# A graph network's second pass: indirect gathers that add onto the edge attributes in place of an addition on VectorE

## The chip, the cores and the metric

The kernel runs on one core of one Trainium2 chip. The core has five engines with an instruction stream each: TensorE (in the profile PE for products and PEld for weight loads), VectorE (DVE), ScalarE (ACT), GpSimd (POOL) and SyncE (SP). They share the on-chip memories SBUF (128 partitions) and PSUM, and wait for each other by semaphores. Data from and to device memory (DRAM) is moved by 16 DMA engines, which carry out transfers that SP, ACT or POOL issue. The metric is the device time of one execution in microseconds.

## The reference

Four graph layers run one after the other over 12,500 nodes of 64 features and 200,000 edges, each followed by a residual and a layer norm. The change concerns the sum over edges of the second:

```python
def _L1_gnn_ref(x, edge_index, edge_attr, W1, b1, W2, b2):
    src, dst = edge_index[0], edge_index[1]
    msg = jax.nn.relu(x[src] + edge_attr)
    agg = jax.ops.segment_sum(msg, dst, num_segments=x.shape[0])
    h = x + agg
    h = jax.nn.relu(h @ W1 + b1)
    return h @ W2 + b2
...
x = _layernorm(x + _L0_gnn_ref(...))   # sum of weight * x[src] by dst
x = _layernorm(x + _L1_gnn_ref(...))   # above
x = _layernorm(x + _L2_gnn_ref(...))   # sum of x[src] by dst, batch norm
x = _layernorm(x + _L3_gnn_ref(...))   # attention over 8 relations
```

Edges come sorted by `dst`.

## The kernel before

The edges are padded to 196 groups (`G`) of 1,024: 128 partitions times `S` = 8 edges. Four passes over the edges (0 to 3) belong to the four layers, and between them dense stages work on 14 blocks of 896 nodes (`NB`, `BC`). A fifth run over the edges, without gathers by index, closes the attention layer.

A pass goes through its groups in 49 rounds (`IT`) of 4 slots (`Q`); group g uses slot q = g mod 4 of the buffers `idx` (source indices), `gat` (gathered rows) and `ea` (edge attributes). In pass 1 each engine runs its own loop over the groups:

- SP (lines 373 to 382) loads indices and attributes of the first four groups, and then of group g + 4 as soon as `s_free[q]` says that slot q is free (`refill`, line 283, and the load behind it, line 381).
- POOL (`gather_pass`, line 480) waits for the slot's indices and for `s_free[q]`, then issues 8 indirect DMAs (line 486). Each takes one index from each of 128 partitions and fetches the row of 64 floats of the node table `x1_d` into `gat`.
- DVE (`prepare1`, line 1055) waits for the 8 gathers and for the attributes and adds both in `ea` (line 1058). Then `sum_windows` (line 924) builds two halves of a one-hot matrix of `dst` in `oh` (line 931), waits for TensorE, and adds the sums of the group's window of nodes to `sum_t` (line 937). Both one-hot operations read two tensors in SBUF.
- ACT (line 560) waits for the addition, takes the ReLU into `msg` (two slots), waits for its end and frees slot q for SP and POOL.
- PE (`sum_pass`, line 669) multiplies the 8 tiles of `msg` with `oh` and accumulates in `p_sum`.

With these inputs every group has one window of 128 nodes. Pass 0 differs in that DVE weighs the rows and frees the slot; in pass 2 PE takes the rows from `gat` directly, and DVE's `prepare2` (line 1079) does nothing. Work is not reordered by any scheduler: each engine executes its stream as written, and `wait_reg` (line 207) is a wait for a semaphore value.

Of the kernel before, what the change touches and what calls it, by code (L numbers as in the profile page):

```python
# [4 lines left out]
N, E, D, R = 12500, 200000, 64, 8  # L5
P, S = 128, 8
# [3 lines left out]
Q = 4  # L10
IT = G // Q
# [25 lines left out]
def program(nc, x, src_p, dst_p, type_p, weight_p, dst_f, type_f, edge_attr, weights, out):  # L37
    f32, i32, i16, bf16 = mybir.dt.float32, mybir.dt.int32, mybir.dt.int16, mybir.dt.bfloat16
    ALU, ACT, AX = mybir.AluOpType, mybir.ActivationFunctionType, mybir.AxisListType
    dram = lambda n, s, d=f32: nc.dram_tensor(n, s, d, kind="Internal").ap()  # L40
    x1_d, x2_d, x3_d = dram("x1_d", (NP, D)), dram("x2_d", (NP, D)), dram("x3_d", (NP, D))
# [8 lines left out]
    with ExitStack() as ctx:  # L50
        sb = lambda n, s, d=f32: ctx.enter_context(nc.sbuf_tensor(n, s, d))
        ps = lambda n, s: ctx.enter_context(nc.psum_tensor(n, s, f32))
        sem = lambda n: ctx.enter_context(nc.semaphore(n))
# [11 lines left out]
        idx = sb("idx", [P, Q, S], i32)  # L65
        gat = sb("gat", [P, Q, S, HROW])
        ea = sb("ea", [P, Q, S, D])
# [74 lines left out]
        s_idx = [sem(f"s_idx{q}") for q in range(Q)]  # L142
        s_gat = [sem(f"s_gat{q}") for q in range(Q)]
        s_free = [sem(f"s_free{q}") for q in range(Q)]
        s_ea = [sem(f"s_ea{q}") for q in range(Q)]
        s_hest = [sem(f"s_hest{q}") for q in range(Q)]
        s_held = [sem(f"s_held{q}") for q in range(Q)]
        s_pre, s_msg = sem("s_pre"), sem("s_msg")
        s_oh = [[sem(f"s_oh{n}_{h}") for h in range(1 if n == 3 else 2)] for n in range(5)]
        s_agg = [sem(f"s_agg{n}") for n in range(5)]  # L150
        s_sum = {n: sem(f"s_sum{n}") for n in (0, 1, 2, 4)}
# [23 lines left out]
        s_table = sem("s_table")  # L175
# [31 lines left out]
        def wait_reg(eng, s, v):  # L207

            eng.wait_ge(s, v)
            eng.sem_inc(s_turn, 1)  # L210

        def group_windows(eng, table, g):
            v = eng.value_load(win[0:1, table, bass.ds(g, 1)], min_val=0, max_val=(NW * G << 16) - 1)  # L213
            return eng.snap((v >> 7) & 511), eng.snap((v & 127) + 1), eng.snap(v >> 16)
# [28 lines left out]
        def of_group(buf, g):  # L243
            return buf[:, bass.ds(g, 1), :].rearrange("p a s -> p (a s)")
# [4 lines left out]
        def by_tile(ap, width):  # L249
            return bc(ap.unsqueeze(2), P, S, width)  # L250
# [215 lines left out]
        @block.gpsimd  # L466
        def _(pool):
            nc.gpsimd.memset(ident[:, :], 0.0).then_inc(s_const, 1)
            pool.wait_ge(s_const, 1)
            exact = dict(allow_small_or_imprecise_dtypes=True)  # L470
            nc.gpsimd.affine_select(out=ident[:, :], in_=ident[:, :], compare_op=ALU.not_equal, fill=1.0, base=0,
                                    pattern=[[-1, 128]], channel_multiplier=1).then_inc(s_const, 1)
            nc.gpsimd.iota(iota[:, :], pattern=[[1, W]], base=0, channel_multiplier=0, **exact).then_inc(s_const, 1)
            nc.gpsimd.iota(fine_col[:, :], pattern=[[FW, NP // FW]], base=0, channel_multiplier=0, **exact)\
                .then_inc(s_const, 1)
            nc.gpsimd.iota(node_col[:, :], pattern=[[W, NW]], base=0, channel_multiplier=1, **exact)\
                .then_inc(s_const, 1)
            nc.gpsimd.iota(rel_col[:, :], pattern=[[1, R]], base=0, channel_multiplier=0, **exact).then_inc(s_const, 1)

            def gather_pass(n, table, width):  # L480
                with pool.Fori(0, IT) as it:
                    for q in range(Q):
                        wait_reg(pool, s_idx[q], it * 16 + 16 * (1 + IT * n))
                        wait_reg(pool, s_free[q], it + (1 + IT * n))
                        for s in range(S):
                            nc.gpsimd.indirect_dma_start(  # L486
                                out=gat[:, q, s, 0:width], out_offset=None, in_=table,
                                in_offset=bass.IndirectOffsetOnAxis(ap=idx[:, q, s:s + 1], axis=0),
                            ).then_inc(s_gat[q], 16)

            gather_pass(0, x, D)
            for n, table in ((1, x1_d), (2, x2_d)):
                pool.wait_ge(s_table, n)
                gather_pass(n, table, D)
            pool.wait_ge(s_table, 4)
            pool.wait_ge(s_keyst, 32)
            gather_pass(3, rel_d, HROW)

            pool.wait_ge(s_alphal, 16)
            with pool.Fori(0, IT) as it:  # L500
                for q in range(Q):
                    g = it * Q + q
                    alpha = of_group(edge_w, g)
                    wait_reg(pool, s_group, it * Q + (q + 1))
                    wait_reg(pool, s_held[q], it * 16 + 16)
                    nc.gpsimd.tensor_tensor(msg[:, q % 2, :, 0:D], gat[:, q, :, 0:D], by_tile(alpha, D), ALU.mult)  # L506
                    wait_reg(pool, s_oh[4][0], it * Q + (q + 1))
                    nc.gpsimd.tensor_tensor(msg[:, q % 2, :, D:HROW], toh[:, q % 2, :, :], by_tile(alpha, R), ALU.mult)\  # L508
                        .then_inc(s_msg, 1)
                    wait_reg(pool, s_msg, it * Q + (2 * G + q + 1))  # L510
                    pool.sem_inc(s_free[q], 1)

            with pool.Fori(0, NI) as it:
                for u in range(2):
                    wait_reg(pool, s_self, it * 2 + (u + 1))
                    width = R * D // 2
                    v = self_h[u].rearrange("p t r d -> p t (r d)")
                    for step in range(3):
                        nc.gpsimd.tensor_tensor(v[:, :, 0:width], v[:, :, 0:width], v[:, :, width:2 * width], ALU.add)\
                            .then_inc(s_pch, 1)  # L520
                        wait_reg(pool, s_pch, it * 6 + (u * 3 + step + 1))
                        width //= 2
                    pool.sem_inc(s_selfsum, 1)
# [3 lines left out]
        def _(act):  # L527
# [31 lines left out]

            with act.Fori(0, IT) as it:  # L560
                for q in range(Q):
                    wait_reg(act, s_pre, it * Q + (q + 1))
                    nc.scalar.activation(msg[:, q % 2, :, 0:D], ea[:, q, :, :], ACT.Relu).then_inc(s_msg, 1)  # L563
                    wait_reg(act, s_msg, it * Q + (G + q + 1))
                    act.sem_inc(s_free[q], 1)
# [70 lines left out]
            with act.If(out_of_order(act)):  # L636
                act.wait_ge(s_ein, 3)
                nc.scalar.activation(any_den, any_self, ACT.Exp).then_inc(s_eout, 1)
                for k in range(2):
                    with act.Fori(0, G) as g:  # L640
                        _, cnt, cum = group_windows(act, 1, g)
# [202 lines left out]
        def _(dve):  # L844
            ch = Chain(dve, s_vch)
            vec = nc.vector
# [140 lines left out]
            def sum_pass(n, width, prepare, done=None):  # L987
                ch.start()
                ch(vec.memset(sum_t[0:max(width, D + 2), :], 0.0))
                with dve.Fori(0, IT) as it:  # L990
                    for q in range(Q):
                        g = it * Q + q
                        first, cnt, cum = group_windows(dve, 0, g)
                        prepare(it, q, g)
                        sum_windows(n, width, g, first, cnt, cum)
                        if done:
                            done(q)
                vec.memset(r1[:, :], 0.0).then_inc(s_sum[n], 1)
# [53 lines left out]
                    layer_norm(0, b, u)  # L1052


            def prepare1(it, q, g):
                wait_reg(dve, s_gat[q], it * 128 + 128 * (1 + IT))
                wait_reg(dve, s_ea[q], it * 16 + 16)
                vec.tensor_tensor(ea[:, q, :, :], ea[:, q, :, :], gat[:, q, :, 0:D], ALU.add).then_inc(s_pre, 1)  # L1058

            sum_pass(1, D, prepare1)  # L1060
            def add_sums(it, u, b):
                wait_reg(dve, s_tr[1], b + 1)
                vec.tensor_tensor(stage[0:D, u, :], p_tr_flat[0:D, 0:BC], sum_t[0:D, nodes(b)], ALU.add)\
                    .then_inc(s_stage[1], 1)
# [11 lines left out]
            two_step(dve, add_sums, finish(1, p_a))  # L1076


            def prepare2(it, q, g):
                pass  # L1080

            sum_pass(2, D, prepare2, lambda q: dve.sem_inc(s_free[q], 1))

            def scale_rows(it, u, b):
                wait_reg(dve, s_xs[u], it * 16 + 16 * (1 + NI * 2))
# [40 lines left out]
            with dve.Fori(0, NI) as it:  # L1126
                for u in range(2):
# [11 lines left out]
                    table = dtab[:, bass.ds(b * BT, BT), :]  # L1139
# [10 lines left out]
            table = dtab[:, :, :].rearrange("p w (c r) -> p w c r", c=2)  # L1150
# [30 lines left out]
            with dve.Fori(0, IT) as it:  # L1181
                for q in range(Q):
                    g = it * Q + q
# [299 lines left out]
```

## Time and profile before

| | |
|---|---|
| median of the runs shown | 10,506.83 us (10,506.04 to 10,506.90) |
| the profiled execution | 10,502.19 us |
| its span | 10,500.4 us |
| PE / DVE / ACT / POOL busy | 35% / 31% / 3% / 62% |
| pass 1, first gather issued to last | 2207.8 to 4200.8 us |

The span is the time between the first and the last record of the trace; the profiled execution's own time is 1.8 us more. A busy share is an average over stages; what an engine's work is worth depends on whether something waits for it. For POOL, an indirect DMA counts as busy while the engine works on the instruction; the transfer itself goes on afterwards. "Issue" stands for time in which an engine waited for nothing that the profile shows.

### The profile page before, as it was taken

How to read it: one execution, taken by the hardware profiler on the slowest of the kernel's cores; microseconds unless marked ns; L12 is line 12 of the kernel's file. 1: busy time of each engine (PE TensorE's matmuls, PEld its weight loads, DVE VectorE, ACT ScalarE, POOL GpSimd, SP SyncE). 2: the span in 40 equal slices, each digit the busy share in tenths (PEclk: the TensorE clock that was granted, in tenths of full speed). 3: DMA queues.
4: the chain of work that ended last, by engine and by line, in shares of the span. 5: the costliest groups of instructions: out<-in, count | busy, mean ns of one | idle time of the engine just before them, and what ended most of it. 6: DMA issues, size and time to landing. Idle time of an engine off the chain costs nothing.

```text
span 10500.4 us, 99249 instructions
## 1 busy us (share of the span) xinstructions
PE 3652.9 (35%) x17244; PEld 3001.3 (29%) x17245; DVE 3231.3 (31%) x5805; ACT 329.6 (3%) x648; POOL 6514.9 (62%) x6716
## 2 busy tenths in 40 slices
PE   3333333443333333533333335721111100015568
PEld 2333333343333333333333332310000000015555
DVE  3222222342222222311111112332222323875544
ACT  0000000010000000000000000100000000000000
POOL 7777777547777777277777772057777775014433
PEclk6665555555656565566666665555555555558885
DMA  2111111122222222111111111333333334012220
GB/s 49 26 26 26 26 26 26 28 50 52 52 52 51 52 52 51 32 26 26 26 26 26 26 26 28 108 99 86 85 86 85 85 85 84 0 28 72 72 59 21
DMA packets 620736, 509.88 MB, mean 49 GB/s; under 512 B 405721, under 2 KB 405721, under 8 KB 620574
## 3 DMA queue, kind: packets, MB, share of 16 engines
q0 software_dynamic: 200704, 212.34, 10.8%
q1 hardware_dynamic: 391778, 239.40, 8.9%
q10 hardware_dynamic: 28224, 57.82, 1.5%
q8 instruction: 9, 0.15, 0.0%
q14 instruction: 21, 0.17, 0.0%
HBM read 405.06 MB, written 103.99 MB: 48 GB/s over the span
## 4 chain that ended last, share of the span: by engine, by line
POOL 56%; issue 23%; DVE 8%; PE 8%; DVEq 3%; DMA 1%; ACT 1%; POOLq 0%; ACTq 0%; SPq 0%; PEldq 0%
POOL gat L486 56%; DVE oh L945 2%; PE p_a L777 2%; PE p_sum L834 1%; DVEq L213 1%; PE p_tr L685 1%; PE p_sum L811 1%; PE p_a L731 0%; PE p_sum L772 0%; PE p_b L828 0%; PE p_a L826 0%; DVE sum_t L1287 0%; DVE sum_t L1253 0%; DVE trip L1265 0%; DVE trip L1299 0%
## 5 line engine op out<-in xcount | busy, mean ns | idle before, releaser
L486 POOL DMA_INDIRECT gat<-x_d,idx x3136 | 3046.2, 971 | 1297.3 <-issue 955.0
L679 PE MATMUL p_sum<-oh,msg 128*66 128x128 f32 (+1 forms) x6272 | 1421.0, 420 | 2621.3 <-DVE oh L931 1311.8
L486 POOL DMA_INDIRECT gat<-rel_d,idx x1568 | 1490.0, 950 | 991.3 <-DMA idx<-key_d 513.8
L679 PEld LDWEIGHTS p_sum<-oh,msg 128*66 128x66 f32 (+1 forms) x6272 | 1277.8, 228 | 2763.9 <-DVE oh L931 2763.9
L486 POOL DMA_INDIRECT gat<-in_x,idx x1568 | 1547.6, 987 | 486.3 <-issue 486.0
L679 PE MATMUL p_sum<-oh,gat 128*64 128x128 f32 x3136 | 707.2, 419 | 1316.8 <-DMA gat<-x_d,idx 1316.8
L679 PEld LDWEIGHTS p_sum<-oh,gat 128*64 128x64 f32 x3136 | 641.0, 226 | 1383.0 <-issue 1383.0
L937 DVE TENSOR_TENSOR sum_t<-sum_t,p_sum 64x128 f32 (+1 forms) x588 | 165.0, 281 | 2766.6 <-PE p_sum L679 2766.6
L931 DVE SCALAR_TENSOR_TENSOR oh<-dstf,fine_col,iota 128x512 f32<-128x512 f32 x1176 | 831.9, 749 | 427.1 <-issue 285.0
L793 PE MATMUL p_sum<-trip_s,oht 128*128 x2344 | 202.4, 238 | 1761.3 <-DVE oht L1193 1761.3
L811 PE MATMUL p_sum<-oh,msg 128*72 128x128 f32 x3136 | 462.7, 311 | 881.7 <-POOL msg L508 877.7
L793 PEld LDWEIGHTS p_sum<-trip_s,oht 128*128 128x128 bf16 x2344 | 168.9, 166 | 1796.3 <-issue 1796.3
L811 PEld LDWEIGHTS p_sum<-oh,msg 128*72 128x72 f32 x3136 | 415.0, 167 | 929.2 <-issue 929.2
L506 POOL TENSOR_TENSOR msg<-gat,edge_w 128x512 f32<-128x512 f32 x196 | 204.7, 1044 | 757.9 <-DMA gat<-he_d 514.5
L1058 DVE TENSOR_TENSOR ea<-ea,gat 128x512 f32<-128x512 f32 x196 | 135.7, 692 | 805.3 <-DMA gat<-x_d,idx 805.3
L1193 DVE TENSOR_SCALAR oht<-drow,node_col 128x1024 bf16<-128x1024 int16 x293 | 149.0, 509 | 617.4 <-remote 450.2
L1196 DVE TENSOR_TENSOR sel<-p_sum,toh 128x384 f32<-128x384 f32 x293 | 163.5, 558 | 394.4 <-PE p_sum L793 390.4
L945 DVE SCALAR_TENSOR_TENSOR oh<-dstf,fine_col,iota 128x512 f32<-128x512 f32 x394 | 277.6, 744 | 4.9
L508 POOL TENSOR_TENSOR msg<-toh,edge_w 128x64 f32<-128x64 f32 x196 | 124.7, 636 | 239.4 <-DVE oh L945 239.4
L1004 DVE COPY msg<-edge_w 128x8 f32 x196 | 34.4, 175 | 735.6 <-DMA gat<-in_x,idx 725.0
L958 DVE TENSOR_TENSOR toh<-typef,rel_col 128x64 f32<-128x64 f32 x197 | 99.0, 502 | 272.5 <-issue 271.8
L563 ACT ACTIVATE msg<-ea 128x512 f32<-128x512 f32 x196 | 123.5, 630 | 1880.8 <-DVE ea L1058 1880.8
(240 smaller groups left out, 3263.9 us busy)
## 6 DMA issues: line engine op xcount, KB each, us to landing
he_d<-gat ACTq DMA_DIRECT2D x196, 288.0 KB, 2.1
gat<-he_d SPq DMA_DIRECT2D x196, 288.0 KB, 2.8
ea<-in_edge_attr SPq DMA_DIRECT2D x196, 256.0 KB, 2.7
gat<-x_d,idx POOLq DMA_INDIRECT x3136
drow<-dst_d SPq DMA_DIRECT2D x196, 256.0 KB, 3.4
rel_d<-sum_t SPq DMA_DIRECT2D x14, 2016.0 KB, 6.4
gat<-in_x,idx POOLq DMA_INDIRECT x1568
gat<-rel_d,idx POOLq DMA_INDIRECT x1568
```

The lines of the kernel that those rows point to most:

```text
L486: nc.gpsimd.indirect_dma_start(out=gat[:, q, s, 0:width], out_offset=None, in_=table, in_offset=bass.IndirectOffsetOnAxis(ap=idx[:, q, s:s ...
L506: nc.gpsimd.tensor_tensor(msg[:, q % 2, :, 0:D], gat[:, q, :, 0:D], by_tile(alpha, D), ALU.mult)
L679: ins = nc.tensor.matmul(p_sum[0:width, 0, 0:W], lhs(q, s), oh[:, 0, s, :], start=(s == 0), stop=(s == S - 1))
L777: ins = nc.tensor.matmul(p_a[:, k, :], tile(xt, u, t, D), wt["wcat"][:, :], start=True, stop=True)
L793: ins = nc.tensor.matmul(p_sum[:, 0, s * 6 * R:(s + 1) * 6 * R], oht_tile[:, :, s], table, start=True, stop=True)
L811: ins = nc.tensor.matmul(p_sum[0:HROW, u, 0:W], msg[:, u, s, :], oh[:, u, s, :], start=(s == 0), stop=(s == S - 1))
L931: vec.scalar_tensor_tensor(out=oh[:, 0, h * half:(h + 1) * half, :], in0=bc(dst.unsqueeze(2), P, half, W), scalar=fine_col[0:P, bass.ds(at ...
L937: vec.tensor_tensor(part, part, p_sum[0:width, 0, 0:W], ALU.add).then_inc(s_acc, 1)
L945: ins = vec.scalar_tensor_tensor(out=oh[:, u, h * half:(h + 1) * half, :], in0=bc(dst.unsqueeze(2), P, half, W), scalar=fine_col[0:P, bass ...
L1058: vec.tensor_tensor(ea[:, q, :, :], ea[:, q, :, :], gat[:, q, :, 0:D], ALU.add).then_inc(s_pre, 1)
L1193: vec.tensor_scalar(oht[:, :], drow[:, q % 2, :], node_col[:, bass.ds(w, 1)], None, ALU.is_equal).then_inc(s_oh[3][0], 1)
L1196: ch2(vec.tensor_tensor(sel[:, :, :, :].rearrange("p s c (k r) -> p s (c k) r", k=3), p_sum[0:P, 0, 0:S * 6 * R].rearrange("p (s c r) -> p ...
```

## The change

In pass 1, POOL's gathers write to the slot of `ea`, with an addition as the DMA's own operation (`compute_op=ALU.add`), so that a row of the node table is added onto the edge attributes that lie there. DVE's addition (line 1058) and its wait for gathers and attributes go; ACT waits for the 8 gathers itself. POOL waits for the slot's indices and attributes; its wait for `s_free[q]` goes, since both loads follow that semaphore on SP. The ReLU's `msg` slot was protected by DVE's order (the addition came after the sum of the group before); now DVE counts finished groups in `s_summed`, which starts at 2, and ACT waits for it. Passes 0, 2 and 3 stay.

```diff
--- before.py
+++ after.py
@@ -145,7 +145,7 @@
         s_ea = [sem(f"s_ea{q}") for q in range(Q)]
         s_hest = [sem(f"s_hest{q}") for q in range(Q)]
         s_held = [sem(f"s_held{q}") for q in range(Q)]
-        s_pre, s_msg = sem("s_pre"), sem("s_msg")
+        s_summed, s_msg = sem("s_summed"), sem("s_msg")
         s_oh = [[sem(f"s_oh{n}_{h}") for h in range(1 if n == 3 else 2)] for n in range(5)]
         s_agg = [sem(f"s_agg{n}") for n in range(5)]
         s_sum = {n: sem(f"s_sum{n}") for n in (0, 1, 2, 4)}
@@ -488,10 +488,23 @@
                                 in_offset=bass.IndirectOffsetOnAxis(ap=idx[:, q, s:s + 1], axis=0),
                             ).then_inc(s_gat[q], 16)
 
+            def gather_onto_attributes():
+                with pool.Fori(0, IT) as it:
+                    for q in range(Q):
+                        wait_reg(pool, s_idx[q], it * 16 + 16 * (1 + IT))
+                        wait_reg(pool, s_ea[q], it * 16 + 16)
+                        for s in range(S):
+                            nc.gpsimd.indirect_dma_start(
+                                out=ea[:, q, s, :], out_offset=None, in_=x1_d,
+                                in_offset=bass.IndirectOffsetOnAxis(ap=idx[:, q, s:s + 1], axis=0),
+                                compute_op=ALU.add,
+                            ).then_inc(s_gat[q], 16)
+
             gather_pass(0, x, D)
-            for n, table in ((1, x1_d), (2, x2_d)):
-                pool.wait_ge(s_table, n)
-                gather_pass(n, table, D)
+            pool.wait_ge(s_table, 1)
+            gather_onto_attributes()
+            pool.wait_ge(s_table, 2)
+            gather_pass(2, x2_d, D)
             pool.wait_ge(s_table, 4)
             pool.wait_ge(s_keyst, 32)
             gather_pass(3, rel_d, HROW)
@@ -559,7 +572,8 @@
 
             with act.Fori(0, IT) as it:
                 for q in range(Q):
-                    wait_reg(act, s_pre, it * Q + (q + 1))
+                    wait_reg(act, s_gat[q], it * 128 + 128 * (1 + IT))
+                    wait_reg(act, s_summed, it * Q + (q + 1))
                     nc.scalar.activation(msg[:, q % 2, :, 0:D], ea[:, q, :, :], ACT.Relu).then_inc(s_msg, 1)
                     wait_reg(act, s_msg, it * Q + (G + q + 1))
                     act.sem_inc(s_free[q], 1)
@@ -1052,12 +1066,12 @@
                     layer_norm(0, b, u)
 
 
-            def prepare1(it, q, g):
-                wait_reg(dve, s_gat[q], it * 128 + 128 * (1 + IT))
-                wait_reg(dve, s_ea[q], it * 16 + 16)
-                vec.tensor_tensor(ea[:, q, :, :], ea[:, q, :, :], gat[:, q, :, 0:D], ALU.add).then_inc(s_pre, 1)
-
-            sum_pass(1, D, prepare1)
+            def unprepared(it, q, g):
+                pass
+
+            for _ in range(2):
+                dve.sem_inc(s_summed, 1)
+            sum_pass(1, D, unprepared, lambda q: dve.sem_inc(s_summed, 1))
             def add_sums(it, u, b):
                 wait_reg(dve, s_tr[1], b + 1)
                 vec.tensor_tensor(stage[0:D, u, :], p_tr_flat[0:D, 0:BC], sum_t[0:D, nodes(b)], ALU.add)\
@@ -1076,10 +1090,7 @@
             two_step(dve, add_sums, finish(1, p_a))
 
 
-            def prepare2(it, q, g):
-                pass
-
-            sum_pass(2, D, prepare2, lambda q: dve.sem_inc(s_free[q], 1))
+            sum_pass(2, D, unprepared, lambda q: dve.sem_inc(s_free[q], 1))
 
             def scale_rows(it, u, b):
                 wait_reg(dve, s_xs[u], it * 16 + 16 * (1 + NI * 2))
```

What stands on DVE at the start of pass 1 before: the loop over groups (line 990) loads the group's window, waits for gathers and attributes, adds, and goes on to the two halves of the one-hot and the sum.

```order
L213 TENSOR_LOAD win
L213 ISA x2
L209 ISA
L209 ISA [waits s_gat0]
L1058 TENSOR_TENSOR ea<-ea,gat 128x512 [waits s_ea0]
L926 UNCONDITIONAL_BRANCH
L926 ISA
L931 REGISTER_ALU
L931 ISA
L931 SCALAR_TENSOR_TENSOR oh<-dstf,fine_col,iota 128x512
L931 ISA
L931 SCALAR_TENSOR_TENSOR oh<-dstf,fine_col,iota 128x512
```

The same place now, with the line numbers of the changed file (line 945 is what 931 was):

```order
L213 TENSOR_LOAD win
L213 ISA x2
L940 UNCONDITIONAL_BRANCH
L940 ISA
L945 REGISTER_ALU
L945 ISA
L945 SCALAR_TENSOR_TENSOR oh<-dstf,fine_col,iota 128x512
L945 ISA
L945 SCALAR_TENSOR_TENSOR oh<-dstf,fine_col,iota 128x512
```

The addition with its two waits is gone, and the one-hot follows the loading of the window.

On POOL, pass 1 before, from the branch into its loop (the wait for `s_table` is for the node table to be complete):

```order
L481 UNCONDITIONAL_BRANCH [waits s_table]
L481 ISA
L209 REGISTER_ALU [waits s_idx0]
L486 DMA gat<-x_d,idx 128x64 [waits s_free0]
L486 DMA gat<-x_d,idx 128x64 x7
L486 DMA gat<-x_d,idx 128x64 [waits s_idx1,s_free1]
L486 DMA gat<-x_d,idx 128x64 x7
```

The same place now:

```order
L492 UNCONDITIONAL_BRANCH [waits s_table]
L492 ISA
L209 REGISTER_ALU [waits s_idx0]
L497 DMA ea<-x_d,idx 128x64 [waits s_ea0]
L497 DMA ea<-x_d,idx 128x64 x7
L497 DMA ea<-x_d,idx 128x64 [waits s_idx1,s_ea1]
L497 DMA ea<-x_d,idx 128x64 x7
```

The count and the order of the gathers stay; they write `ea` in place of `gat`, and the wait ahead of each group is for `s_ea` in place of `s_free`.

## Rows read from the trace of the kernel before

**Rows 1.** The page, busy time: us, share of the span, instructions

```profile
PE 3652.9 (35%) x17244; PEld 3001.3 (29%) x17245; DVE 3231.3 (31%) x5805; ACT 329.6 (3%) x648; POOL 6514.9 (62%) x6716
```

**Rows 2.** The page, chain that ended last, shares by line

```profile
POOL gat L486 56%; DVE oh L945 2%; PE p_a L777 2%; PE p_sum L834 1%; DVEq L213 1%; PE p_tr L685 1%; PE p_sum L811 1%; PE p_a L731 0%; PE p_sum L772 0%; PE p_b L828 0%; PE p_a L826 0%; DVE sum_t L1287 0%; DVE sum_t L1253 0%; DVE trip L1265 0%; DVE trip L1299 0%
```

**Rows 3.** Groups by line: names, shapes, count | busy us, mean ns | idle before, releasers

```profile
L486 POOL DMA_INDIRECT gat<-x_d,idx x3136 | 3046.2, 971 | 1297.3 <-issue 955.0 <-DMA idx<-in_src_p 342.3
...
L486 POOL DMA_INDIRECT gat<-rel_d,idx x1568 | 1490.0, 950 | 991.3 <-DMA idx<-key_d 513.8 <-issue 477.6
...
L506 POOL TENSOR_TENSOR msg<-gat,edge_w 128x512 f32<-128x512 f32 x196 | 204.7, 1044 | 757.9 <-DMA gat<-he_d 514.5 <-DVEq L984 242.9 <-POOL msg L508 0.6
...
L1058 DVE TENSOR_TENSOR ea<-ea,gat 128x512 f32<-128x512 f32 x196 | 135.7, 692 | 805.3 <-DMA gat<-x_d,idx 805.3
...
L508 POOL TENSOR_TENSOR msg<-toh,edge_w 128x64 f32<-128x64 f32 x196 | 124.7, 636 | 239.4 <-DVE oh L945 239.4
```

**Rows 4.** Line 486 in pass 1: duration ns min/median/max, first and last start

```profile
L486 POOL DMA_INDIRECT gat<-x_d,idx x1568: 940/944/1312, 2207.8 to 4200.8; - x196
```

**Rows 5.** Line 486 in stretches of passes 0, 1, 2: length, busy us (count), PEclk, DMA

```profile
400.00:1900.00 1500.00, 1145.88 (x1163) 0.58 0.14 26
2400.00:4150.00 1750.00, 1330.65 (x1377) 0.58 0.23 52
4400.00:6200.00 1800.00, 1371.55 (x1407) 0.67 0.14 26
```

**Rows 6.** Time line, a group of pass 1: start us, us, engine, line

```profile
3001.11 0.94 POOL L486 DMA_INDIRECT gat<-x_d,idx  x1 [0.30 <-issue]
3002.36 0.94 POOL L486 DMA_INDIRECT gat<-x_d,idx  x1 [0.30 <-issue]
3002.59 0.69 DVE L1058 TENSOR_TENSOR ea<-ea,gat 128x512 f32<-128x512 f32 x1 [4.07 <-DMA gat<-x_d,idx]
3003.20 1.41 DVE L931 SCALAR_TENSOR_TENSOR oh<-dstf,fine_col,iota 128x512 f32<-128x512 f32 x2
3003.40 0.63 ACT L563 ACTIVATE msg<-ea 128x512 f32<-128x512 f32 x1 [9.55 <-DVE ea L1058]
3003.61 1.16 POOL L486 DMA_INDIRECT gat<-x_d,idx  x1 [0.30 <-issue]
...
3004.98 0.33 SPq L381 DMA_DIRECT2D ea<-in_edge_attr  x1
...
3008.41 0.28 DVE L937 TENSOR_TENSOR sum_t<-sum_t,p_sum 64x128 f32 x1 [3.81 <-PE p_sum L679]
```

**Rows 7.** Time line, a group of pass 2

```profile
5003.28 0.28 DVE L937 TENSOR_TENSOR sum_t<-sum_t,p_sum 64x128 f32 x1 [6.64 <-PE p_sum L679]
...
5004.94 1.41 DVE L931 SCALAR_TENSOR_TENSOR oh<-dstf,fine_col,iota 128x512 f32<-128x512 f32 x2 [1.38 <-issue]
5005.25 1.25 POOL L486 DMA_INDIRECT gat<-x_d,idx  x1 [0.30 <-issue]
```

**Rows 8.** Time line, the end of pass 1

```profile
4200.81 0.94 POOL L486 DMA_INDIRECT gat<-x_d,idx  x1 [0.30 <-issue]
4204.26 0.69 DVE L1058 TENSOR_TENSOR ea<-ea,gat 128x512 f32<-128x512 f32 x1 [4.80 <-DMA gat<-x_d,idx]
...
4205.07 0.63 ACT L563 ACTIVATE msg<-ea 128x512 f32<-128x512 f32 x1 [10.28 <-DVE ea L1058]
```

**Rows 9.** Loads of the edge attributes, from issue to landing

```profile
DMA to landing us min/median/max: 2.5/2.7/4.0
```

**Rows 10.** Time line, the start of pass 1

```profile
2205.17 1.78 SPq L292 DMA_DIRECT2D idx<-in_src_p  x4
...
2206.99 1.86 SPq L377 DMA_DIRECT2D ea<-in_edge_attr  x4
2207.84 0.94 POOL L486 DMA_INDIRECT gat<-x_d,idx  x1 [171.63 <-DMA idx<-in_src_p]
```

**Rows 11.** The page, the gathers' queue: packets, MB, share of 16 engines

```profile
q0 software_dynamic: 200704, 212.34, 10.8%
```

## The prediction

> **What bounds the kernel now.** I read the page from the top: first the busy time by engine, where GpSimd leads with 62% of the span [rows 1], then the chain of work that ended last, where one line of GpSimd, the indirect gather, has 56% of the span and nothing of VectorE's has more than 2% [rows 2]. The groups of instructions then say what that line is: gathers of 128 rows, 944 ns as a rule and 966 to 985 in the mean of a pass, each with some 0.3 us of idle time behind it that is put down to issue [rows 3 to 5]. So a pass of 196 groups x 8 = 1,568 gathers lasts as long as GpSimd needs to issue them: in pass 1 the first starts at 2207.8 and the last at 4200.8, 1,993 us [rows 4]. The time line of pass 1 shows how the others follow: the last gather of a group lands at 3002.59, VectorE adds (0.69 us), ScalarE does the ReLU, VectorE builds the one-hot (1.41 us), and at 3008.41 adds the sum, 5.8 us after the landing, while a group comes every 10.1 us [rows 6]. Everything but GpSimd has idle time to spare in each group.
>
> **What GpSimd loses to VectorE now.** The same time line shows one gather in eight that is longer: the one that begins at 3003.61, inside the one-hot's stretch (3003.20 to 3004.61), takes 1.16 us in place of 0.94. The one that began at 3002.36, before the addition, ran its 0.94 us although the addition lay over it from 2.59 to 3.28 [rows 6]. In pass 2 the gather that begins at 5005.25, inside the one-hot of 5004.94, takes 1.25 [rows 7]. So a gather is held when it *begins* within such an operation of VectorE, and not when it has begun before. (The Trainium skill, SBUF — State Buffer, Who interferes with whom, says the same of an operation with two SBUF inputs beside a GpSimd instruction that reads SBUF, whoever starts first keeping the shared port; the trace agrees with both halves.) Over a whole pass the loss is the mean against the undisturbed 944 ns: 1145.88/1163 = 985 in pass 0, 1330.65/1377 = 966 in pass 1, 1371.55/1407 = 975 in pass 2 [rows 5]. Times 1,568: 65, 35 and 48 us.
>
> **The change part by part.**
>
> *VectorE's addition goes:* 196 x 692 ns = 135.7 us of VectorE [rows 3]. VectorE waits 805 us for those landings anyway [rows 3], so this is idle time made longer. What it costs GpSimd is nothing as far as the rows show (the undisturbed 3002.36). It also stood ahead of the one-hot: without it VectorE goes from a group's sum straight to the next one-hot, as in pass 2, where the one-hot begins 1.38 us after the sum ends [rows 7]. That moves the one-hot against the gathers. I therefore put pass 2's loss in the place of pass 1's: 48 - 35 = +13 us; the ends are no loss at all, -35 us, and pass 0's, 65 - 35 = +30 us.
>
> *The ReLU waits for the gathers itself.* In the last group, which nothing hides, the addition and what follows it took 4205.07 - 4204.26 = 0.8 us up to the ReLU [rows 8]. Once: -0.8 us. The ReLU's second wait, for the sum two groups back, is never late: that sum is done 4 us before the next landing (3008.41 + 0.28 against 3012.7, a group of 10.1 us after 3002.59).
>
> *GpSimd waits for the slot's attributes, no longer for the slot.* The wait stands ahead of the first gather of each group; behind it are all the gathers that follow, and so the whole pass. The attributes are asked for at 3004.98, after the ReLU has freed the slot [rows 6], and land in 2.7 us, at most 4.0 [rows 9]: 3009.0 at the latest. The slot's turn comes with the fourth group on: 3001.11 + 3 x 10.1 = 3031. The wait is covered by some 22 us of three other groups, more if gathers get longer, and costs nothing. At the start of the pass there is no such cover: the gathers began at 2207.84, while the first attributes are issued at 2206.99 [rows 10] and land 2.7 to 4.0 us later, 2209.7 to 2211.0. Once: +2 us.
>
> *The gather adds.* This is the term that decides, and no row of the trace shows an accumulating transfer. 1,568 instructions carry it, and each 13.4 ns on one of them is 21 us, 0.2% of the time, which is about what a measurement of this kernel can tell from no change. From below: the work for a row is the same for GpSimd and the engines of the queue read the destination by themselves: 0. From above: GpSimd does for the destination all that it does for a whole second gather: +944 ns, +1,480 us. Between: what part of the 944 ns goes with the rows? GpSimd's own two multiplications bound the fixed part: 636 ns for 64 elements per partition and 1,044 for 512 [rows 3] leave 636 - 64 x (1044 - 636)/448 = 578 ns for none. An estimate: the gather's 944 ns are 578 fixed and 366 for 128 rows. Without the addition a row has two addresses, where it is read and where it is written; with it three, since what stands at the destination must be read too. Half of 366 more is 183 ns. I take this one, because it rests on the nearest rows on the same engine: 1,568 x 0.183 = +287 us.
>
> That the result lands later by a microsecond or two costs nothing within the pass: GpSimd does not wait for landings but through the attributes, which have those 22 us. After the last group it costs once what it is, about 1 us.
>
> *Sum.* The profiled execution took 10,502.2 us (the median of the runs shown is 10,506.8, 0.04% more). 10,502.2 + 287 + 13 + 2 - 0.8 + 1 = 10,804 us, 2.9% slower. The forecast's own range has the price between 50 and 300 ns: 10,502 + 78 + 13 and 10,502 + 470 + 13, so about 10,590 to 10,990.
>
> **Rivals.**
>
> *1. The list of reads is all the work, and it doubles.* If GpSimd's time goes with the longer of two lists, the reads, which become two for each row, then the 366 ns double: 1,568 x 0.366 = +574, about 11,090 us; with no fixed part at all it is the second gather of above, 11,980. For it: each row of a plain gather has one read and one write, so nothing in the trace tells which of the two lists takes the time. Against it: the writes would then have to be free beside the reads. The Trainium skill (Collectives: The Full Stack, The bandwidth ceiling: the fold count and why AG ≠ RS ≠ AR) says of an adding transfer that the addition itself is free but needs two reads, both on one ring, so that it runs at about half the copy's rate. No run here shows it; by that rule the sum would be this rival's 11,090.
>
> *2. The price is nothing.* The addition is the business of the engines behind the queue, and GpSimd's instruction stays at 944 ns. For it: a gather of 72 elements has the same shape of time as one of 64 (950 and 971 ns in the mean [rows 3]), so it isn't bytes that cost. Then the one-hot's place decides alone: 10,502 + 1 to 3 of start and end, -35 to +30, thus 10,470 to 10,535. With pass 2's loss it is 10,518, no change that can be measured.
>
> *3. Faster: the price is nothing and the one-hot falls between two beginnings.* This is the other side. Its place is the third gather of each group, its price the 35 us that pass 1 now loses: 10,502 - 35 + 2 = 10,469, 0.3% faster. It decides only if the price of adding is under 0.02 us, and if the one-hot, which lasts 1.41 us where gathers begin every 1.25 us, lets every beginning pass; since 1.41 is more than 1.25, some beginning lies in every one-hot, and only one that falls at the seam of its two halves would go unhurt. That speaks against it.
>
> *4. The engines of the queue become the bound.* The gathers' queue has 10.8% of 16 engines' span [rows 11]: 0.108 x 10,500 x 16 / 6,272 gathers = 2.9 us of engine time for each, 0.18 us on each of 16. GpSimd brings one every 1.25 us, so reading, adding and writing would have to take 6.9 times as long for a row as copying does now. From that point on the landings, not GpSimd, set the pace; at ten times it is 1.8 us for each gather, +0.56 x 1,568 = +880 us, 11,380. It would show as GpSimd or ScalarE waiting for transfers. Against it: the factor is large, and the engines are idle nine tenths of the time.
>
> **How the numbers follow.** The forecast 0.35; rival 1 0.25; rival 2 0.22 (0.14 within 0.2%, 0.08 slower by more); rival 3 0.06; rival 4 0.07; 0.05 for a price beyond a second gather. Slower: 0.35 + 0.25 + 0.08 + 0.07 + 0.05 = 0.80; no change 0.14; faster 0.06. The range goes from 10,480, which leaves out most of rival 3, to the second gather's 11,980, which leaves out 0.05 and the tail of rival 4: about 0.85 within. The point is the forecast's, 10,804.
>
> **What would show it.** In the profile after, the gathers onto the attributes stand in a group of their own beside pass 2's plain gathers: their mean less pass 2's is the price, 0.18 us forecast, and 1,568 times it should be the whole difference. Idle time behind a gather should stay at 0.30 us. The gathers that begin within a one-hot should be the long ones. No wait of GpSimd for the attributes but the first should appear, and ScalarE should wait for the transfers where VectorE did. The forecast is wrong if both gathers have one mean (rivals 2 and 3), if the difference is near 0.37 or 0.94 (rival 1), or if GpSimd's gathers are as short as before while the groups come further apart (rival 4).

## The result and the profile after

The changed kernel takes 11,468.5 us in the median of 8 runs, the kernel before 10,507.8 on the same chip: 9.1% slower, ratio 1.0914 with a 95% interval of 1.0902 to 1.0926. The profiled executions have spans of 11,459.2 and 10,500.4 us, 958.8 apart.

The page's busy times after, against [rows 1]:

```profile
PE 3647.3 (32%) x17244; PEld 3004.0 (26%) x17245; DVE 3103.4 (27%) x5609; ACT 329.4 (3%) x648; POOL 7469.6 (65%) x6716
```

GpSimd has 955 us more, VectorE 128 less. In the chain that ended last, the gathers of [rows 2] now stand on two lines, with 60% together:

```profile
POOL gat L486 39%; POOL ea L497 21%; DVE oh L959 2%; PE p_a L791 1%; PE p_sum L848 1%; DVEq L213 1%; PE p_sum L825 1%; PE p_tr L699 1%; PE p_a L745 0%; PE p_sum L786 0%; PE p_b L842 0%; PE p_a L840 0%; DVE sum_t L1298 0%; DVE sum_t L1264 0%; DVE trip L1310 0%
```

The groups by line show the new gathers (line 497), pass 2's plain ones (486) and ScalarE's ReLU, against [rows 3]:

```profile
L497 POOL DMA_INDIRECT ea<-x_d,idx x1568 | 2469.1, 1575 | 653.4 <-issue 478.1 <-DMA ea<-in_edge_attr 175.3
...
L486 POOL DMA_INDIRECT gat<-x_d,idx x1568 | 1529.7, 976 | 648.8 <-issue 477.5 <-DMA idx<-in_src_p 171.3
...
L577 ACT ACTIVATE msg<-ea 128x512 f32<-128x512 f32 x196 | 123.3, 629 | 2836.2 <-DMA ea<-x_d,idx 2836.2
```

A gather that adds takes 1,575 ns in the mean, a plain one 976. The ReLU now waits for the transfers, as VectorE's addition did. The line's own view has what [rows 4] had, and what GpSimd waited for:

```profile
L497 POOL DMA_INDIRECT ea<-x_d,idx x1568: 1542/1549/2081, 2213.1 to 5158.8; - x196
...
  issue: 478.1, 1567
  DMA ea<-in_edge_attr: 175.3, 1
```

The median is 1,549 ns in place of 944; the idle time behind a gather is the same 0.30 us (478 us over 1,567); and there is one single wait for the attributes, at the start. The busy time of pass 1's 1,568 gathers, before and after (length, busy us and count, clock, transfers):

```profile
2207.00:4202.00 1995.00, 1516.40 (x1568) 0.59 0.23 52
```

```profile
2213.00:5161.00 2948.00, 2469.13 (x1568) 0.55 0.27 35
```

That is 2,469.1 - 1,516.4 = 952.7 us of the 958.8. A group of pass 1 on the time line, against [rows 6]:

```profile
3012.30 0.63 ACT L577 ACTIVATE msg<-ea 128x512 f32<-128x512 f32 x1 [14.27 <-DMA ea<-x_d,idx]
...
3018.17 1.55 POOL L497 DMA_INDIRECT ea<-x_d,idx  x1 [0.30 <-issue]
3018.98 1.41 DVE L945 SCALAR_TENSOR_TENSOR oh<-dstf,fine_col,iota 128x512 f32<-128x512 f32 x2 [1.38 <-issue]
3020.03 1.79 POOL L497 DMA_INDIRECT ea<-x_d,idx  x1 [0.30 <-issue]
...
3027.42 0.63 ACT L577 ACTIVATE msg<-ea 128x512 f32<-128x512 f32 x1 [14.48 <-DMA ea<-x_d,idx]
```

The gathers take 1.55 us each; the one that begins at 3020.03, within the one-hot, takes 1.79. A group comes every 15.1 us (3012.30 to 3027.42, from ReLU to ReLU). Start and end of the pass, against [rows 10] and [rows 8]:

```profile
2209.45 1.86 SPq L377 DMA_DIRECT2D ea<-in_edge_attr  x4
2213.08 1.58 POOL L497 DMA_INDIRECT ea<-x_d,idx  x1 [175.35 <-DMA ea<-in_edge_attr]
```

```profile
5158.75 1.55 POOL L497 DMA_INDIRECT ea<-x_d,idx  x1 [0.30 <-issue]
5162.75 0.63 ACT L577 ACTIVATE msg<-ea 128x512 f32<-128x512 f32 x1 [15.04 <-DMA ea<-x_d,idx]
```

The first gather begins 3.63 us after the first attribute load was issued, where it began 0.85 us after it before: +2.8 us. From the end of the last gather's instruction to the ReLU it is 5162.75 - 5160.30 = 2.45 us, before 4205.07 - 4201.75 = 3.32: -0.9 us. The page's line of the gathers' queue, against [rows 11]:

```profile
q0 software_dynamic: 376320, 212.34, 12.8%
```

The bytes are the same; packets went from 200,704 to 376,320, which is 112 more for each of the 1,568 gathers, 144 in place of 32. The page's line of all packets, before and after, shows what kind they are:

```profile
DMA packets 620736, 509.88 MB, mean 49 GB/s; under 512 B 405721, under 2 KB 405721, under 8 KB 620574
```

```profile
DMA packets 796352, 509.88 MB, mean 44 GB/s; under 512 B 606425, under 2 KB 606425, under 8 KB 796190
```

Packets under 512 bytes grew by 200,704, which is 128 for each gather, as many as it has rows of 256 bytes. The queue's share grew by 0.128 x 11,459 - 0.108 x 10,500 = 333 us of each of 16 engines, 0.21 us for each gather. So adding makes work for the transfer engines too, but GpSimd brings a gather only every 1.85 us, so they are far from being the bound.

### The profile page after: what moved, and what is told of

It reads as the page before. It is cut to its first block, busy times and chain, and to the rows that moved or that the text cites. A ratio compares the mean times of both kernels' runs of the same rounds, so it can differ in the third digit from the quotient of the medians.

```text
span 11459.2 us, 99006 instructions
## 1 busy us (share of the span) xinstructions
PE 3647.3 (32%) x17244; PEld 3004.0 (26%) x17245; DVE 3103.4 (27%) x5609; ACT 329.4 (3%) x648; POOL 7469.6 (65%) x6716
## 3 DMA queue, kind: packets, MB, share of 16 engines
q0 software_dynamic: 376320, 212.34, 12.8%
## 4 chain that ended last, share of the span: by engine, by line
POOL 60%; issue 22%; PE 7%; DVE 7%; DVEq 2%; DMA 1%; ACT 0%; POOLq 0%; ACTq 0%; SPq 0%; PEldq 0%
POOL gat L486 39%; POOL ea L497 21%; DVE oh L959 2%; PE p_a L791 1%; PE p_sum L848 1%; DVEq L213 1%; PE p_sum L825 1%; PE p_tr L699 1%; PE p_a L745 0%; PE p_sum L786 0%; PE p_b L842 0%; PE p_a L840 0%; DVE sum_t L1298 0%; DVE sum_t L1264 0%; DVE trip L1310 0%
## 5 line engine op out<-in xcount | busy, mean ns | idle before, releaser
L497 POOL DMA_INDIRECT ea<-x_d,idx x1568 | 2469.1, 1575 | 653.4 <-issue 478.1
L486 POOL DMA_INDIRECT gat<-x_d,idx x1568 | 1529.7, 976 | 648.8 <-issue 477.5
L848 PE MATMUL p_sum<-w_wcat,xt 64*128 64x512 f32 x196 | 172.4, 1069 | 0.0
```

Source lines behind the costliest of these rows:

```text
L486: nc.gpsimd.indirect_dma_start(out=gat[:, q, s, 0:width], out_offset=None, in_=table, in_offset=bass.IndirectOffsetOnAxis(ap=idx[:, q, s:s ...
L497: nc.gpsimd.indirect_dma_start(out=ea[:, q, s, :], out_offset=None, in_=x1_d, in_offset=bass.IndirectOffsetOnAxis(ap=idx[:, q, s:s + 1], a ...
L848: ins = nc.tensor.matmul(p_sum[:, k, :], tile(xt, u, t, D), wt["wcat"][:, :], start=True, stop=True)
```

## Experiments

My theory after the result: the adding form of the gather costs GpSimd 605 ns each (the price, from here on) and is nearly the whole of the loss (1,568 x 0.605 = 949 us); the rest of the change is worth some ten microseconds. What a gather loses because it begins within an operation of VectorE is called the hold. Open was what the 605 ns depend on, since the prediction had 183.

**The change without the operation**

```diff
                                 in_offset=bass.IndirectOffsetOnAxis(ap=idx[:, q, s:s + 1], axis=0),
-                                compute_op=ALU.add,
                             ).then_inc(s_gat[q], 16)
```

> The changed kernel with the operation alone taken out: the gathers of pass 1 overwrite the attributes (so the addition is left out of the result), while their destination, the wait for the attributes, the ReLU's waits and VectorE's shorter loop stay as changed. Theory (the whole price sits in the adding form of the gather, 1,549 against 944 ns): the gathers are back at 944 ns, and what is left of the change is the one-hot's new place (35 us better to 30 us worse) and some 5 us at the start of the pass: 10,475 to 10,540 us. Rival (the new destination beside the attribute loads, or the new wait, has a part in the 961 us): gathers longer than 944 ns or idle time over 0.30 us behind them, and 10,600 us or more.

This run leaves the addition out of the result. Measured: 10,522.8 us (11 runs) against 10,511.0 of before (15 runs), ratio 1.0011, 1.0002 to 1.0020. The gathers of pass 1 in their own view, and in the stretch of [rows 5]:

```profile
L497 POOL DMA_INDIRECT ea<-x_d,idx x1568: 940/944/1462, 2212.5 to 4216.5; - x196
```

```profile
2400.00:4150.00 1750.00, 1333.08 (x1369) 0.61 0.24 52
```

The median is 944 again, the mean 1333.08/1369 = 974 where before had 966: the one-hot's new place costs 8 ns x 1,568 = 12 us, pass 2's loss as the prediction had it. So destination, waits and order together are worth these 12 us, and the theory stands.

**The operation without the change**

```diff
-            def gather_pass(n, table, width):
+            def gather_pass(n, table, width, op=ALU.bypass):
...
+                                compute_op=op,
...
-                gather_pass(n, table, D)
+                gather_pass(n, table, D, ALU.add if n == 1 else ALU.bypass)
```

> The kernel before with one thing added: the gathers of pass 1 add onto what lies in their old buffer (old rows, so the sums are other numbers), and VectorE's addition, its wait and the old order stay. Theory (the adding form alone costs, and VectorE's addition cost nothing before): 1,549 ns for each gather of pass 1, 1,568 x 0.605 = 949 us more than before, 11,440 to 11,490 us. Rival (part of the change's cost comes from the new order, and the addition that went gave something back): 20 us or more away from the changed kernel.

This run adds onto old rows, so its sums are other numbers. Measured: 11,479.4 us, ratio 1.0923, 1.0906 to 1.0940, which can't be told from the changed kernel's 1.0914. The price needs nothing else of the change. Pass 1's gathers have a busy time of 2,486.3 us, 17 more than in the changed kernel:

```profile
2209.00:5175.00 2966.00, 2486.33 (x1568) 0.55 0.27 35
```

The time line of a group says why:

```profile
3011.15 1.55 POOL L486 DMA_INDIRECT gat<-x_d,idx  x1 [0.30 <-issue]
3012.82 0.69 DVE L1059 TENSOR_TENSOR ea<-ea,gat 128x512 f32<-128x512 f32 x1 [9.11 <-DMA gat<-x_d,idx]
3013.00 1.93 POOL L486 DMA_INDIRECT gat<-x_d,idx  x1 [0.30 <-issue]
3013.42 1.41 DVE L932 SCALAR_TENSOR_TENSOR oh<-dstf,fine_col,iota 128x512 f32<-128x512 f32 x2
```

Here VectorE's addition (3012.82 to 3013.51) does hold a gather: the one that begins at 3013.00, within it, takes 1.93 us. In the kernel before it lay between two beginnings [rows 6]. Over the pass, the hold is what the busy time has above 1,568 x 1.549 = 2,428.8 us: 57 us here, 40 in the changed kernel, where it is the one-hot that holds. So with the longer gathers the addition and its place would have cost some 17 us, which the change saves.

**Fewer rows**

```diff
-                        for s in range(S):
+                        for s in (2, 3):
                             nc.gpsimd.indirect_dma_start(
-                                out=ea[:, q, s, :], out_offset=None, in_=x1_d,
-                                in_offset=bass.IndirectOffsetOnAxis(ap=idx[:, q, s:s + 1], axis=0),
+                                out=ea[0:64, q, s, 0:64], out_offset=None, in_=x1_d,
+                                in_offset=bass.IndirectOffsetOnAxis(ap=idx[0:64, q, s:s + 1], axis=0),
                                 compute_op=ALU.add,
...
```

and so for 128, 32 and 16 rows, and plain in pass 2. The rows that are not fetched are left out of the result.

> The changed kernel with the eight gathers of a group cut to 128, 64, 32 and 16 rows (two each), adding in pass 1 and plain in pass 2; the other rows are left out. By the theory that the price goes with the rows (605/128 = 4.7 ns a row) and the split of the prediction (578 ns fixed, 2.86 ns a row): plain 944, 761, 669, 624 ns, adding 1,549, 1,063, 821, 700 ns. By the rival that the adding form has a fixed price: adding less plain is 605 ns at every number of rows. If the split of the prediction was wrong, the plain gathers show it: with nothing fixed they would be 944, 472, 236, 118.

Measured (one execution): lines 497 to 515 are adding gathers of 128, 64, 32 and 16 rows, lines 527 to 542 plain ones, each with ns min/median/max:

```profile
L497 POOL DMA_INDIRECT ea<-x_d,idx x392: 1547/1564/1588, 2211.8 to 4934.6; - x196
...
L503 POOL DMA_INDIRECT ea<-x_d,idx x392: 1416/1427/1446, 2215.6 to 4938.2; - x196
...
L509 POOL DMA_INDIRECT ea<-x_d,idx x392: 1337/1341/1878, 2219.0 to 4941.6; - x196
...
L515 POOL DMA_INDIRECT ea<-x_d,idx x392: 1304/1306/1325, 2222.3 to 4945.4; - x196
...
L527 POOL DMA_INDIRECT gat<-x_d,idx x392: 950/962/1347, 5115.7 to 7057.2; - x196
...
L532 POOL DMA_INDIRECT gat<-x_d,idx x392: 899/904/911, 5118.3 to 7059.7; - x196
...
L537 POOL DMA_INDIRECT gat<-x_d,idx x392: 858/862/869, 5120.7 to 7062.1; - x196
...
L542 POOL DMA_INDIRECT gat<-x_d,idx x392: 842/854/1392, 5123.0 to 7064.7; - x196
```

The price, adding less plain, is 602, 523, 479 and 452 ns. Neither expectation holds as a whole: 150 ns go with the rows between 16 and 128, and about 450 do not. And the plain gather is hardly shorter with fewer rows: 962 to 854 ns. The prediction's split (578 fixed, 366 for the rows) would have made that 944 to 624. The page's line of the queue:

```profile
q0 software_dynamic: 269696, 157.75, 9.7%
```

With 32 packets for each of the 4,704 plain gathers, 119,168 are left, 76 for each adding one, whose rows are 60 in the mean: a packet for each row and 16 more. Between 16 and 128 rows an adding gather thus gets 112 packets more, a plain one none, and the price grows by 150 ns. Whether GpSimd's time goes to these packets is not shown.

**Still fewer rows.** The same edit with 16, 8, 4 and 2 rows; the other rows are left out.

> As the run with fewer rows, with 16, 8, 4 and 2 rows (two gathers of a group each), adding in pass 1 and plain in pass 2; the other rows are left out. That run gave a price of 602, 523, 479 and 452 ns at 128, 64, 32 and 16 rows: some 430 ns for none and 1.3 ns a row. Theory (the fixed part belongs to the instruction, whatever it moves): at 16, 8, 4 and 2 rows the price goes on along that line, 452, 441, 436, 433 ns. Rival (what looks fixed is a cost for each of the 16 transfer engines, of which 16 rows still use all): with 8, 4, 2 engines at work it falls to about 226, 113, 57 ns.

Measured (one execution): adding with 8 and 2 rows (lines 503 and 515), plain with 8 and 2 (532 and 542):

```profile
L503 POOL DMA_INDIRECT ea<-x_d,idx x392: 1312/1328/1337, 2216.7 to 4799.9; - x196
...
L515 POOL DMA_INDIRECT ea<-x_d,idx x392: 1319/1323/1401, 2223.6 to 4806.8; - x196
...
L532 POOL DMA_INDIRECT gat<-x_d,idx x392: 850/856/863, 4979.3 to 6821.8; - x196
...
L542 POOL DMA_INDIRECT gat<-x_d,idx x392: 845/857/1372, 4983.9 to 6826.5; - x196
```

With the medians of the other two (1,313 and 842 at 16 rows, 1,328 and 862 at 4), the price is 471, 472, 466, 466 ns at 16, 8, 4 and 2 rows: flat. (At 16 rows the run above had 452; so far do two runs differ.) So it does not go with the number of engines that have a row to move, and the line of the run above (down to 433) isn't met either; below 16 rows nothing falls any more. A cost for each of the 16 engines is not excluded by this, though. The page's line of the queue in this run:

```profile
q0 software_dynamic: 200704, 115.77, 6.6%
```

That is 32 packets for each of the 6,272 gathers of the run, as many as plain gathers of 128 rows have. A gather of 2 rows has as many packets as one of 16, so an engine without a row seems to be sent something all the same, and the price is flat where the number of packets is.

**Fewer bytes.** The same with always 128 rows, of 64, 32, 16 and 8 features; the other features are left out.

> The changed kernel with the eight gathers of a group cut to 64, 32, 16 and 8 of the 64 features (two each, always 128 rows), adding in pass 1 and plain in pass 2; the other features are left out. By the theory that the price goes with rows, whatever their length: adding 1,549 ns and plain 944 ns for all four. By the rival that it goes with the bytes that are added: 605 ns halve with each step, adding 1,549, 1,246, 1,095, 1,020 ns.

Measured (one execution), the widest and the narrowest, adding (497, 515) and plain (527, 542):

```profile
L497 POOL DMA_INDIRECT ea<-x_d,idx x392: 1549/1549/1582, 2214.9 to 5145.7; - x196
...
L515 POOL DMA_INDIRECT ea<-x_d,idx x392: 1542/1549/1567, 2226.4 to 5156.8; - x196
...
L527 POOL DMA_INDIRECT gat<-x_d,idx x392: 940/944/997, 5329.4 to 7327.8; - x196
...
L542 POOL DMA_INDIRECT gat<-x_d,idx x392: 940/947/1347, 5337.0 to 7335.5; - x196
```

The adding gather takes 1,549 ns at 64 features and at 8, and the two widths between have the same median. The bytes that are added cost GpSimd nothing that shows here.

**An adding transfer without indices**

```diff
...
+                    if q % 2 == 0:
+                        pool.dma_start(ea[:, q, 0, :], x2_d[0:P, :]).then_inc(s_side, 16)
+                    else:
+                        pool.dma_start(ea[:, q, 0, :], x2_d[0:P, :], accum_op=ALU.add).then_inc(s_side, 16)
...
```

This stands behind the gathers of each group of pass 2, in the kernel before; a wait for `s_side` ahead of it and a joining of two semaphores of another stage are not shown.

> The kernel before, with one more transfer for each group of pass 2, issued by GpSimd without indices: 128 rows of 256 bytes from the node table to a part of the attribute buffer that pass 2 leaves alone, plain for the even groups and adding for the odd ones, 98 of each (GpSimd waits for the one before, long landed). Theory (the price belongs to adding in a transfer that GpSimd describes, whichever way the rows are named): adding less plain is near the 605 ns of the gathers, 450 to 750 ns. Rival (it belongs to the indirect form alone): less than 200 ns.

Measured (one execution), plain (line 508) and adding (line 510):

```profile
L508 POOL DMA_DIRECT2D ea<-x_d x98: 596/606/611, 4390.4 to 6563.4; - x98
L510 POOL DMA_DIRECT2D ea<-x_d x98: 1002/1014/1038, 4401.6 to 6574.6; - x98
```

1,014 - 606 = 408 ns, outside both expectations: the price isn't the indirect form's alone, but it is a third less than the gathers' 605. In proportion the two are close, 1.67 and 1.64 times the plain form. Why, the run doesn't say. The page's line of the queue:

```profile
q0 software_dynamic: 217984, 218.81, 11.7%
```

These are 17,280 packets more than before, which comes out as 32 for each of 99 plain transfers (98 and one ahead of the pass) and 144 for each of 98 adding ones, as with the gathers. So the number of packets alone doesn't set the price: it is the same 144, at 408 ns and at 605.

**The one-hot with one operand in PSUM.** This edit belongs to the other term of the prediction, what GpSimd loses to VectorE. Bank `p_b` is idle in passes 0 to 2.

```diff
+            iota_p = p_b[0:P, 0, 0:W]
...
-                            scalar=fine_col[0:P, bass.ds(at, 1)], in1=bc(iota[0:P, :].unsqueeze(1), P, half, W),
+                            scalar=fine_col[0:P, bass.ds(at, 1)], in1=bc(iota_p.unsqueeze(1), P, half, W),
...
                 ch(vec.memset(sum_t[0:max(width, D + 2), :], 0.0))
+                ch(vec.tensor_copy(iota_p, iota[0:P, :]))
```

> The kernel before, with one edit that has nothing to do with adding gathers: in passes 0 to 2 the row of numbers that the one-hot is compared with is read from a copy in PSUM, so that the one-hot reads one tensor in SBUF in place of two. Theory (a gather is held where it begins within an operation of VectorE that reads two tensors in SBUF): in passes 1 and 2 the gathers come down to 944 to 950 ns in the mean, which is worth 35 + 48 us; in pass 0 the multiplication still reads two, and 0 to 65 us go: 10,365 to 10,430 us. Rival (any operation of VectorE holds it, or the one-hot's writing does): means of 966 to 987 ns as before, 10,495 to 10,525 us.

Measured: 10,352.2 us, ratio to the kernel before 0.9849, 0.9836 to 0.9863: 1.5% faster. The gathers of passes 1 and 2 and of pass 0:

```profile
L486 POOL DMA_INDIRECT gat<-x_d,idx x3136: 940/944/961, 2143.2 to 6226.7; - x196
L486 POOL DMA_INDIRECT gat<-in_x,idx x1568: 940/944/1687, 11.5 to 1969.9; - x196
```

The kernel before had, in passes 1 and 2:

```profile
L486 POOL DMA_INDIRECT gat<-x_d,idx x3136: 938/944/1474, 2207.8 to 6378.8; - x196
```

The longest of 3,136 is 961 ns now, before 1,474. In pass 0, too, the hold is gone, though the multiplication there still reads two tensors in SBUF; its stretch of [rows 5] now has a mean of 943 ns in place of 985:

```profile
400.00:1900.00 1500.00, 1133.72 (x1202) 0.59 0.16 27
```

On the time line a gather begins within the one-hot and isn't held:

```profile
3004.02 1.40 DVE L933 SCALAR_TENSOR_TENSOR oh<-dstf,fine_col,p_b 128x512 f32<-128x512 f32 x2
...
3004.43 0.94 POOL L486 DMA_INDIRECT gat<-x_d,idx  x1 [0.30 <-issue]
```

The one-hot lies from 3004.02 to 3005.42; the gather of 3004.43 begins 0.41 us into it, as the long one of [rows 6] did, and takes its 0.94 us. So it was the one-hot's second operand in SBUF that held it. (The Trainium skill, SBUF — State Buffer, Who interferes with whom, has it that a VectorE instruction with at most one SBUF input, outside the 2-port modes, does not contend with GpSimd; these rows agree.) The profiled executions' spans are 10,500.4 - 10,348.7 = 151.7 us apart, which is the whole hold of passes 0 to 2, 65 + 35 + 48 [rows 5], and a little; the medians are 160 apart, and the time lies below the 10,365 to 10,430 that was expected.

**Both together.** The changed kernel with this edit.

> The changed kernel with the one-hot's row of numbers read from PSUM, as in the run of that edit on the kernel before (10,352 us). Theory (the price of adding and the loss to VectorE's two-input operations are two separate terms): the adding gathers stand at 1,549 ns in median and mean, and the time is 10,352 + 1,568 x 0.605 + 4 = 11,305 us, within 20. Rival (the longer gather is itself partly VectorE's hold, since it reads and writes more in SBUF): the adding gathers get shorter than 1,540 ns, and the time is under 11,270 us.

Measured: 11,306.9 us, ratio to the kernel before 1.0759, 1.0741 to 1.0777. The adding gathers by line:

```profile
L497 POOL DMA_INDIRECT ea<-x_d,idx x1568 | 2429.7, 1550 | 652.9 <-issue 478.2 <-DMA ea<-in_edge_attr 174.7
```

The mean is 1,550, as the median was: nothing holds them. Price and hold are two terms that add up, and the price stands without a hold by VectorE.

## Why the prediction was wrong

Its direction held and the time lies within its wide range, which ran from no change to a second gather and so says little. But the forecast of 10,804 us has less than a third of the loss, and its own range, 10,590 to 10,990, was missed. By its own steps:

- *What bounds the kernel:* held. GpSimd's pass-1 gathers have 952.7 us more of busy time, and the span is 958.8 us longer.
- *VectorE's addition goes, 0 us, and the one-hot moves, +13:* held where it can be measured alone (+12 us in the run without the operation). In the changed kernel the hold is 1,575 - 1,549 = 26 ns for each gather against 23 before (1516.40/1568 - 944), +4 us. "Nothing" for the addition was true of the kernel before alone; with longer gathers it would have cost some 17 us.
- *The ReLU's waits, -0.8:* -0.9. *The wait for the attributes, 0 within the pass and +2 at its start:* one wait, +2.8. *A later landing, +1:* it did not come later; from the end of the last gather's instruction to the ReLU are 2.45 us, where VectorE's addition followed after 2.51.
- *The gather adds, +183 ns:* this is the step that failed. It measured 605 ns, 949 us in place of 287. Two things in it were wrong. The fixed part of a plain gather was taken from GpSimd's multiplications, 578 ns; it is some 850 (842 to 862 ns at 2 to 16 rows), so rows have about 100 of the 944 ns and not 366. And the step let adding cost only by rows. The rows' part is near the estimate (150 ns from 16 to 128 rows against 183), by chance, from too large a base and too small a factor; but some 450 to 470 ns come with the adding form whatever it moves, and for these the sum had no term. The bound from above, a second gather's 944 ns, held.
- *Rivals:* rival 1 (reads double, 11,090) is nearer in time but wrong in kind, as the price does not go away with the rows; the 605 ns are neither its 0.37 us nor its 0.94, and no rival had a fixed price for the adding form. Rivals 2 and 3, no price, are out with 1,549 ns. Rival 4, the engines of the queue, is out: the last gather lands 2.45 us behind its instruction, no later than before, and GpSimd waits for none of them. The queue's 0.18 us for each gather on each engine grew by 0.21, to about twice. The rate halved by two reads, which the Trainium skill has in Collectives: The Full Stack (The bandwidth ceiling: the fold count and why AG ≠ RS ≠ AR), speaks of this side, and the size agrees; the packets also became smaller, so the two reads are not shown to be the cause. GpSimd's time, which decides here, is another matter, and the prediction was wrong to draw rival 1's 11,090 from that rule.

The account of the profiled difference: 949 price, 4 hold, 5.2 later first gather (2213.08 - 2207.84, of which 2.8 are the attributes and 2.5 lie ahead of the pass), -0.9 at the end of the pass: 957 of 958.8 us.

What the fixed 450 to 470 ns are made of stays open. The runs exclude the bytes, the number of rows, the buffer that is added to, a hold by VectorE and the indirect form alone. Left are a cost for the instruction as a whole and one for each of the 16 engines, as far as it serves them all whatever the rows; no run here tells them apart, and the profile does not show the inside of GpSimd's instruction.

## What to carry to other kernels

Where GpSimd's issuing of gathers is the bound, an addition moved into the gather is paid on GpSimd, once for each instruction: here 8 x 0.6 us in each group, to save 0.69 us on an engine that had time to spare. An unknown form of an instruction should be given a fixed term of its own in the sum, not a share of the known form's variable part; and the variable part is read from a run that varies it, not from other operations of the same engine. In a kernel with this bound, look first for VectorE operations beside the gathers that read two tensors in SBUF, and let them read one from an idle bank of PSUM: it gave 1.5% here.

## What the hardware showed unexpectedly

- A plain indirect gather takes 944 to 962 ns for 128 rows and 842 to 862 for 2 to 16: some nine tenths of it are fixed.
- An adding gather of 128 rows has 144 packets in place of 32, among them 128 more under 512 bytes: one for each row.
- A direct transfer of 128 rows of 256 bytes takes GpSimd 606 ns, a third less than the gather's 944, and 1,014 adding.
- One operand of a VectorE operation moved from SBUF to PSUM took 160 us from a kernel whose bound is GpSimd, while the operation itself became no slower (1.41 and 1.40 us for both halves of a one-hot).
